# A 4-bit FFN behind a conditioned projection: h stays unscaled, its low halves on the vector engine, and another order of the first tiles

## The diff under test

ScalarE's eight rescales in place go. The high half of every block and of every difference is made by ScalarE with `scale=h_factor`, the low half of every one by the vector engine with the same factor; GpSimd makes none. The differences are taken of the unscaled blocks. The low halves stand in new places of the vector engine's queue, those of T1 to T4 of the second half of the tokens in units 2 and 3. In the phase of units 0 and 1, down sums 5 and 6 of unit 0 move ahead in that queue. The order of the first eight tiles becomes 4, 5, 6, 7, 0, 1, 2, 3, two loads of x are exchanged, and the matmul that spreads the largest value of h goes into the middle of a tile.

```diff
-H_ORDER = (4, 5, 0, 1, 6, 7, 2, 3)
+H_ORDER = (4, 5, 6, 7, 0, 1, 2, 3)
...
-            load_x(nc.sync, 0)
+            load_x(nc.sync, 3)
             load_scales(GATE)
             load_scales(UP)
             load_scales(DOWN)
-            load_x(nc.sync, 3)
+            load_x(nc.sync, 0)
...
-            def hidden_lo(j, which):
-                pool.wait_ge(h_hi_done[j], operand(which))
...
-                nc.gpsimd.tensor_tensor(operand_half(j, 1, which), scaled_of(j, which), operand_half(j, 0, which),
-                                        ALU.subtract).then_inc(h_lo_done[j], 1)
...
             def hidden_hi(j, which):
-                if which in (B11, B21):
-                    nc.scalar.activation(operand_half(j, 0, which), raw_of(j, which), ACT.Copy,
-                                         scale=h_factor[:, j:j + 1]).then_inc(h_hi_done[j], 1)
-                    return
-                if which in (B12, B22):
-                    act.wait_ge(h_scaled_done[j], 1 if which == B12 else 2)
-                else:
+                if which in (T1, T2, T3, T4):
                     act.wait_ge(t_done[j], 4 if j else {T1: 1, T2: 2, T3: 3, T4: 4}[which])
-                nc.scalar.activation(operand_half(j, 0, which), scaled_of(j, which), ACT.Copy).then_inc(h_hi_done[j], 1)
-
-            def rescale(j, which):
...
+                nc.scalar.activation(operand_half(j, 0, which), full_of(j, which), ACT.Copy,
+                                     scale=h_factor[:, j:j + 1]).then_inc(h_hi_done[j], 1)
...
-            for which in (B12, B22):
-                rescale(0, which)
-                hidden_hi(0, which)
+            hidden_hi(0, B12)
+            hidden_hi(0, B22)
...
             def hidden_lo(j, which):
                 dve.wait_ge(h_hi_done[j], operand(which))
+                if j and which == B12:
+                    dve.wait_ge(product_done, products_before(1))
                 nc.vector.scalar_tensor_tensor(
-                    operand_half(j, 1, which), raw_of(j, which), h_factor[:, j:j + 1], operand_half(j, 0, which),
-                    ALU.mult, ALU.subtract).then_inc(h_early_lo_done[j], 1)
+                    operand_half(j, 1, which), full_of(j, which), h_factor[:, j:j + 1], operand_half(j, 0, which),
+                    ALU.mult, ALU.subtract).then_inc(h_lo_done[j], 1)
...
             largest_h(0, 2)
-            scale(0, GATE, 1)
             largest_h(0, 3)
             most_h(0)
+            scale(0, GATE, 1)
             turn(0, GATE, 1)
+            h_across(0)
             shift(0, UP, 0)
-            h_across(0)
             shift(0, UP, 1)
+            h_units(0)
             mask(0, UP)
             scale_units(0, UP)
-            scale(0, UP, 0)
-            h_units(0)
-            turn(0, UP, 0)
             hidden_lo(0, B11)
             hidden_lo(0, B21)
+            scale(0, UP, 0)
+            turn(0, UP, 0)
...
             shift(1, UP, 0)
             add_down(0, 1)
             shift(1, UP, 1)
+            hidden_lo(1, B12)
+            hidden_lo(1, B22)
+            hidden_lo(0, T1)
             mask(1, UP)
             scale_units(1, UP)
             add_down(0, 2)
             difference_of(0, T3)
             inter(1, C11)
             add_down(0, 3)
+            hidden_lo(0, T2)
             inter_lo(1, C11)
             difference_of(0, T4)
             turn(1, UP, 0)
             inter(1, C21)
             add_down(0, 4)
             inter_lo(1, C21)
+            hidden_lo(0, T3)
+            add_down(0, 5)
+            hidden_lo(0, T4)
             turn(1, UP, 1)
             shift(1, DOWN, 0)
             shift(1, DOWN, 1)
             mask(1, DOWN)
             scale_units(1, DOWN)
-            add_down(0, 5)
+            add_down(0, 6)
             difference_of(1, T1)
-            add_down(0, 6)
...
                 for kc in range(KC):
+                    if j == 1 and n == 1 and i == 0 and kc == 2:
+                        spread(h_largest[:, 0:1], 1, h_largest_done, 1, h_top_done)
```

More of the change, by code:

```diff
@@ L76 @@
 SPLIT = {key: n for n, key in enumerate((B11, B21, B12, B22, T1, T2, T3, T4))}
-LATE = {key: n for n, key in enumerate((B12, B22, T1, T2, T3, T4))}
-H_ORDER = (4, 5, 0, 1, 6, 7, 2, 3)
+H_ORDER = (4, 5, 6, 7, 0, 1, 2, 3)
 DIRECT, PRODUCTS, SUMS, QUADS, TILES, OPERANDS = 8, 14, 3, 4, 8, 7
@@ L211, in build @@
         units_ready = sem("units_ready")
-        h_scaled_done = [sem(f"h_scaled_done{j}") for j in range(2)]
         t_done = [sem(f"t_done{j}") for j in range(2)]
         h_hi_done = [sem(f"h_hi_done{j}") for j in range(2)]
-        h_early_lo_done = [sem(f"h_early_lo_done{j}") for j in range(2)]
         h_lo_done = [sem(f"h_lo_done{j}") for j in range(2)]
@@ L282, in difference, with full_of @@
             return raw_of(0, {T1: B12, T2: B22, T3: B11, T4: B21}[which])
-        def scaled_of(j, which):
+        def full_of(j, which):
             return raw_of(j, which) if which in (B11, B12, B21, B22) else difference(which)
@@ L434, in down_lo @@
                     ALU.subtract).then_inc(w_lo_done, 1)
-            def hidden_lo(j, which):
-                pool.wait_ge(h_hi_done[j], operand(which))
-                if j and which == B12:
-                    pool.wait_ge(product_done, products_before(1))
-                nc.gpsimd.tensor_tensor(operand_half(j, 1, which), scaled_of(j, which), operand_half(j, 0, which),
-                                        ALU.subtract).then_inc(h_lo_done[j], 1)
             pool.wait_ge(row_made, 2)
@@ L454, in _ @@
                     scale(0, DOWN, 1)
-                    hidden_lo(0, B12)
-                    hidden_lo(0, B22)
                     scale(1, GATE, 0)
@@ L462, in _ @@
                     sums(1, GATE)
[L463 to L466, removed]
                     scale(1, UP, 0)
@@ L469, in _ @@
                     weights_lo(1, GATE)
-                    hidden_lo(0, T3)
-                    hidden_lo(0, T4)
                     sums(1, UP)
@@ L480, in _ @@
                     scale(i, GATE, 1)
-                    if u == 2:
-                        for which in (T1, T2, T3, T4):
-                            hidden_lo(1, which)
                     sums(i, GATE)
@@ L511, in hidden_hi @@
             def hidden_hi(j, which):
-                if which in (B11, B21):
-                    nc.scalar.activation(operand_half(j, 0, which), raw_of(j, which), ACT.Copy,
-                                         scale=h_factor[:, j:j + 1]).then_inc(h_hi_done[j], 1)
-                    return
-                if which in (B12, B22):
-                    act.wait_ge(h_scaled_done[j], 1 if which == B12 else 2)
-                else:
-                    act.wait_ge(t_done[j], 4 if j else {T1: 1, T2: 2, T3: 3, T4: 4}[which])
-                nc.scalar.activation(operand_half(j, 0, which), scaled_of(j, which), ACT.Copy).then_inc(h_hi_done[j], 1)
-            def rescale(j, which):
[L523 to L526, removed]
+                if which in (T1, T2, T3, T4):
+                    act.wait_ge(t_done[j], 4 if j else {T1: 1, T2: 2, T3: 3, T4: 4}[which])
+                nc.scalar.activation(operand_half(j, 0, which), full_of(j, which), ACT.Copy,
+                                     scale=h_factor[:, j:j + 1]).then_inc(h_hi_done[j], 1)
             def weights_hi(i, kind, stage):
@@ L606, in _ @@
             hidden_hi(0, B21)
-            weights_hi(0, UP, 1)
             keep_half(1, 1, 0)
             keep_half(1, 1, 1)
+            weights_hi(0, UP, 1)
             weights_hi(0, UP, 2)
-            for which in (B12, B22):
-                rescale(0, which)
-                hidden_hi(0, which)
+            hidden_hi(0, B12)
+            hidden_hi(0, B22)
             keep_half(1, 2, 0)
@@ L619, in _ @@
             keep_half(1, 3, 1)
-            rescale(0, B11)
             down_hi(0, 0)
@@ L624, in _ @@
             inter_hi(0, C11)
-            rescale(0, B21)
             inter_hi(0, C21)
@@ L629, in _ @@
             hidden_hi(1, B21)
-            for which in (B12, B22):
-                rescale(1, which)
-                hidden_hi(1, which)
+            hidden_hi(1, B12)
+            hidden_hi(1, B22)
             gelu(0, C12)
@@ L642, in _ @@
             gelu(1, C11)
-            rescale(1, B11)
             weights_hi(1, GATE, 3)
             hidden_hi(0, T3)
-            rescale(1, B21)
             gelu(1, C21)
@@ L823, in difference_of @@
                 if which == T1:
-                    dve.wait_ge(h_scaled_done[j], 3)
-                    dve.wait_ge(h_lo_done[0], 6 if j else LATE[B22] + 1)
+                    dve.wait_ge(h_lo_done[0], 8 if j else 4)
                     nc.vector.tensor_tensor(t1, b12, b11, ALU.subtract).then_inc(t_done[j], 1)
@@ L835, in difference_of @@
                     dve.wait_ge(t_done[j], 2)
-                    dve.wait_ge(h_scaled_done[j], 4)
                     nc.vector.tensor_tensor(t4, b21, t2, ALU.subtract).then_inc(t_done[j], 1)
@@ L923, in _ @@
```

(13 more changed lines are left out.)

## The program it belongs to

```python
def reference(x, itok, cond_w, gate_q, gate_s, up_q, up_s, down_q, down_s):
    # x (32, 64, 512) f32, itok (32,), cond_w (200, 64, 64) f32
    # *_q: two 4-bit codes per int32 word; *_s: one f32 scale per 32 values
    w = cond_w[itok]
    h = jnp.einsum('bct,bcd->bdt', x, w)                 # 2048 tokens x 512
    gate = h @ dequant(gate_q, gate_s).T                 # 2048 x 4096
    up = h @ dequant(up_q, up_s).T
    inter = gelu_tanh(gate) * up
    return x + inter @ dequant(down_q, down_s).T         # (32, 64, 512)
```

## The kernel as it stood

| what | us |
|---|---|
| median of 3 runs (lowest, highest) | 969.85 (968.99, 970.65) |
| the profiled execution's own time, its span | 969.21, 967.4 |
| busy in the span: TensorE, VectorE, ScalarE, GpSimd | 955.2, 738.0, 379.8, 420.3 |
| busy in 90 to 100 us: TensorE; granted clock | 7.16 of 10; 0.83 |
| matmuls in 200 to 930 us; granted clock | 3384 in 730.0, one each 0.216; 1.00 |
| busy in 60 to 90 us: VectorE | 7.62, 9.09 and 8.91 of 10 each |
| busy in 100 to 120 us: VectorE | 17.66 of 20 |

### One profiled run, no edit

How to read it: one execution, slowest core, us unless ns; L and a number is a source line. 1 busy time by engine, 2 the same in 40 slices (tenths; PEclk the granted TensorE clock), 3 DMA queues, 4 the chain that set the end, 5 groups by cost and what they waited for, 6 DMA issues and landing times.

```text
span 967.4 us, 12594 instructions
## 1 busy us (share of the span) xinstructions
PE 955.2 (99%) x4516; PEld 445.6 (46%) x4516; DVE 738.0 (76%) x948; ACT 379.8 (39%) x546; POOL 420.3 (43%) x369
## 2 busy tenths in 40 slices
PE   7998999999999999999999999999999999999998
PEld 7743444444444444444444444444444444444443
DVE  4978787777868778686877768687776868778546
ACT  2583453343434333333443333443333343433321
POOL 5568583442616344261534527144351724536000
PEclk9999999999999999999999999999999999999999
DMA  8401101110100111011011101101110010100013
GB/s 223 77 12 21 15 13 17 19 12 12 24 12 13 13 23 13 12 19 16 13 12 22 15 13 16 21 13 12 18 19 12 13 24 13 12 1 0 1 44 131
DMA packets 143360, 23.92 MB, mean 25 GB/s; under 512 B 138626, under 2 KB 138626, under 8 KB 143298
## 3 DMA queue, kind: packets, MB, share of 16 engines
q1 hardware_dynamic: 142290, 22.60, 13.4%
q0 software_dynamic: 384, 0.39, 0.2%
q10 hardware_dynamic: 624, 0.12, 0.1%
HBM read 18.89 MB, written 4.19 MB: 24 GB/s over the span
## 4 chain that ended last, share of the span: by engine, by line
PE 94%; ACT 2%; DVE 2%; issue 1%; DMA 0%; SPq 0%; DVEq 0%
PE bank L1078 30%; PE bank L1080 30%; PE bank L1079 30%; PE bank L1062 3%; DVE shifted L733 0%; ACT hidden L520 0%; ACT split L584 0%; DVE acc L873 0%; ACT hidden L525 0%; DMA split<-L_cond_weights 0%; ACT hidden L513 0%; DVE h_full L837 0%; DVE h_full L833 0%; ACT w_down L556 0%; DMA who_first<-itok_B 0%
## 5 line engine op out<-in xcount | busy, mean ns | idle before, releaser
L1078 PE MATMUL bank<-hidden,w_hi 128*128 128x512 f16 x888 | 337.6, 380 | 0.0
L1079 PE MATMUL bank<-hidden,w_hi 128*128 128x512 f16 x888 | 337.6, 380 | 0.0
L1080 PE MATMUL bank<-hidden,w_lo 128*128 128x512 f16 x888 | 337.6, 380 | 0.0
L873 DVE SCALAR_TENSOR_TENSOR acc<-bank,down_unit,acc 128x512 f32<-128x512 f32 x256 | 189.6, 741 | 83.7 <-PE bank L1080 82.4
L1078 PE MATMUL bank<-w_down,split 128*128 128x512 f16 x512 | 194.5, 380 | 2.8 <-DVE acc L873 2.8
L1080 PE MATMUL bank<-w_down,split 128*128 128x512 f16 x512 | 194.6, 380 | 0.0
L1079 PE MATMUL bank<-w_down,split 128*128 128x512 f16 x512 | 194.5, 380 | 0.0
L575 ACT ACTIVATE part<-part,gate_unit 128x512 f32<-128x512 f32 x90 | 64.8, 720 | 243.8 <-DVE part L850 243.8
L1078 PEld LDWEIGHTS bank<-hidden,w_hi 128*128 128x128 f16 x888 | 86.9, 98 | 111.1 <-ACT part L563 9.4
L850 DVE TENSOR_TENSOR part<-bank,part 128x1024 f32<-128x1024 f32 x90 | 109.2, 1213 | 34.9 <-PE bank L1080 33.4
L1080 PEld LDWEIGHTS bank<-hidden,w_lo 128*128 128x128 f16 x888 | 87.0, 98 | 105.3 <-issue 0.8
(11 more groups left out here) (95 smaller groups left out, 815.6 us busy)
## 6 DMA issues: line engine op xcount, KB each, us to landing
acc<-x SPq DMA_DIRECT2D x8, 512.0 KB, 5.7
packed<-L_ffn_gate_W_packed SPq DMA_DIRECT2D x64, 64.0 KB
packed<-L_ffn_up_W_packed SPq DMA_DIRECT2D x64, 64.0 KB, 2.0
packed<-L_ffn_down_W_packed SPq DMA_DIRECT2D x64, 64.0 KB, 2.3
out<-acc SPq DMA_DIRECT2D x16, 256.0 KB, 2.0
scales<-L_ffn_gate_scales SPq DMA_DIRECT2D x64, 4.0 KB
scales<-L_ffn_up_scales SPq DMA_DIRECT2D x64, 4.0 KB, 2.0
scales<-L_ffn_down_scales SPq DMA_DIRECT2D x64, 4.0 KB, 2.2
```

The lines of the kernel that those rows point to most:

```text
L873: nc.vector.scalar_tensor_tensor(tile, down_bank(k), down_unit[:, u % 2:u % 2 + 1], tile, ALU.mult, ALU.add).then_inc(acc_done, 1)
L1078: nc.tensor.matmul(ps, a_hi, b_hi, start=(opens and n == 0), stop=False, skip_group_check=True)
L1079: nc.tensor.matmul(ps, a_hi, b_lo, start=False, stop=False, skip_group_check=True)
L1080: made = nc.tensor.matmul(ps, a_lo, b_hi_for_lo, start=False, stop=(n == len(terms) - 1), skip_group_check=True)
```

## Expected

TensorE, working 955.2 of 967.4 us, was taken to bound the kernel. 969.85 - 4.5 (wait in unit 1) + 3.6 (start) + 0.4 (low halves) = 969.3, set at 969.0 us, between 965.3 and 971.8.

## On the chip

The kernel now needs 0.73% more time.

| | us |
|---|---|
| before, median of 4 runs (lowest, highest) | 970.17 (968.99, 970.65) |
| after, median of 4 runs (lowest, highest) | 976.99 (976.14, 977.29) |
| ratio of after to before, 95% interval | 1.0073 (1.0057 to 1.0089) |
| the profiled execution's own time, its span | 977.17, 975.4 |
| busy in the span: TensorE, VectorE, ScalarE, GpSimd | 956.6, 743.2, 373.0, 395.6 |

The account below looks back on a forecast made before the run.

Parts of the forecast that it names:

- the wait in unit 1: TensorE's 2.84 us wait for down sum 5 and 1.7 us of slow clock go: minus 4.5 us.
- The start: Tiles 6 and 7 move to second place; TensorE wants tile 7 at 12.0 us, its block lands at 15.6: plus 3.6 us.
- The low halves: T1 to T4 of the second half fall into units 2 and 3, little vector-engine slack: plus 0.4 us.
- the strongest way to slower: Units 2 and 3: low halves delay down sums, TensorE waits 2.5 us, clock costs 1.7: 973 us; slower by over 0.2%: 0.17.
- the one to faster: At the start, the blocks of tile 7 land in time: 965.2 us; chance of faster by over 0.2%: 0.33.
- GpSimd's relief: GpSimd gives up low halves, which speeds the vector engine's other work; counted within the 0.4 us for units 2 and 3.

## Afterwards

### Why the prediction was wrong

The prediction was 969.0 us, within 965.3 and 971.8 us, and the measured time 976.99 us against 970.17 us before.

The main cause of the measured outcome is that the 4.5 us booked for the wait in unit 1 were not won. Right behind that wait stands a second limit: `inter(1, C22)`, the vector engine's multiplication that empties the bank for TensorE's second up product of unit 2. On the kernel before, with two down sums alone moved, the old wait went and the time was 970.86 us against 970.18. In the changed kernel this step could not come earlier because six low halves, moved from GpSimd to the vector engine, stand ahead of it. With these six reduced from 1.28 us to a copy of 0.42 us, TensorE's wait there was gone and the kernel took 971.66 us, 5.3 us less.

So what the change cost elsewhere stood uncovered. With the order of the first tiles put back, the changed kernel took 973.8 us, 3.2 us less; with the four low halves of units 2 and 3 alone reduced it took 974.6 us, 2.4 us less. Together with the 0.7 us of the moved sums that makes 6.3 of the 6.8 us; the rest is not traced to a cause. With all twelve low halves on the vector engine that the change moved there reduced, the changed kernel took 969.48 us, 7.5 us less. That is what the low halves cost in the vector engine's queue, and not what moving them cost, as this kernel still has GpSimd relieved of them.

**The start: right.** The prediction said that TensorE would come to tile 7 at about 12.0 us, that its last conditioning block would land at 15.6 us, and that these 3.6 us would come back nowhere. TensorE waited 1.50 and 2.14 us for tiles 6 and 7, together 3.64 us, and its first product came 4.10 us later; another 0.46 us went where the stream of small matmuls had to start anew. The run with the old order gained 3.2 us. Its profiled execution waited 1.0 us for a gather and 0.6 us for the largest value of h; waits of this kind, 1.1 and 0.2 us, also stand in the kernel before with the two down sums moved, and none in the profiled execution of the kernel before itself.

**The wait of unit 1: the wait went, the gain did not stay.** The prediction took the 2.84 us of waiting for down sum 5 and 1.7 us of slow clock as 4.5 us won, since TensorE waited for long only there. They were won at that place: the delay against before fell from 4.3 to -0.3 us. This is the step that failed first. Seven microseconds further on TensorE needs `inter(1, C22)`, which began at 102.01 us before, 2.1 us ahead of the up product at 104.13 us. Whatever frees TensorE ahead of it by more than about 1.4 us, the slack left when its 0.70 us are counted, only makes it wait there. With the two down sums alone moved, on the kernel before, a new wait of 3.07 us stood at that product, and the moved sum of 0.74 us, now ahead of the chain that ends in `inter(1, C22)`, had made that step later itself.

**The low halves: left out in unit 1, mis-sized in units 2 and 3.** The prediction put 0.4 us on them, all in units 2 and 3, and counted down sum 5 at about 85 us; it began at 91.50 us. Six of them (1.28 us each, one 1.87 us) stand in unit 1 ahead of the transpose with which the chain to `inter(1, C22)` starts. The vector engine's queue had no room there: it was busy 31.42 of 33.3 us from 64 to 97.3 us, and from 71 to 99 us it shows no idle time at all. The transpose came at 93.35 us instead of 88.64, the chain took its 13.4 us, and TensorE waited 0.34 and 3.07 us with 1.7 us of slow clock behind, 5.1 us in place of the 4.5 us that were saved.

The low halves did not push that transpose far back. Of its 4.7 us of lateness 4.0 us come from the later start, and TensorE shares these. They used up what would have brought it forward: with the six reduced it came at 88.91 us, in spite of the later start. The four of units 2 and 3 cost TensorE another 0.37, 0.55 and 1.46 us of waits; with these four reduced the kernel took 2.4 us less, where the prediction had 0.4 us. The prediction had named something near it as the strongest way to slower, waits of 2.5 us in units 2 and 3 with the slow clock behind them, at 973 us. Those waits came, without a slow clock; what it left out was unit 1. That rival lay outside its own range, which ended at 971.8 us, and so did the one to faster: its 965.2 us, below 965.3, is 965.4 us by its own terms (969.0 - 3.6).

**GpSimd's relief: real, and used up.** GpSimd's low halves went, and its busy time fell from 420.3 to 395.6 us. The vector engine's other work got shorter: its low halves took 21.6 us in all instead of 5.1, and its busy time rose only from 738.0 to 743.2 us. In unit 1, ahead of the transpose, two shifts of packed codes took 0.42 us each instead of 1.69 and 1.68, and the four `inter_lo` (the low halves of the inner result) 4.87 us together instead of 7.28. That is 4.9 us, set against 9.0 us of work put in; most of the rest went into idle time of the queue, which waited 4.3 us there before and 1.8 us after. Not all of the contention went. GpSimd's making of weights met the queue at other places: one `inter_lo` took 2.61 us at 83.11 us where it had taken 1.41, and one low half 1.87 us.

With four low halves moved from ahead of the transpose into the vector engine's idle time of 4.12 us behind it, a low half took 2.12 us instead of 1.28 and GpSimd's `w_row` 2.04 us instead of 1.05. The chain grew from 13.4 to 18.4 us, and the kernel took 978.02 us. The Trainium skill, SBUF — State Buffer, section "SBUF: two separate sides", says that the port pair that VectorE and GpSimd share is an exclusive lock held for a whole instruction, and that a VectorE operation with two SBUF inputs takes it against a GpSimd operation that reads SBUF. The trace agrees in so far as both kinds of instruction here are of that sort and both engines lose time at once, by the numbers just given; that a lock is the cause is not shown by a run.

The sum by laying the two traces against each other, matmul by matmul: 4.1 us at the start, -4.4 us up to 97 us (the wait with its slow clock, -4.6, and 0.2 of small shifts), +5.4 us at the second up product of unit 2 with the slow clock behind, +2.9 us in units 2 and 3, together 8.0 us between the two profiled spans, of which the medians show 6.8 us.

### What to carry to other kernels

A wait that is taken away is worth only the distance to the next limit, so before it is booked as a gain, ask of each later thing that TensorE needs how long ahead of its use it was ready. Where a chain of fixed length over two engines ends at such a thing, what counts is when the chain starts, and work put ahead of its start costs what the queue's idle time there does not take up. An engine's idle time in the middle of such a chain is not free room, if it waits there for an engine with which it contends.

### What the runs showed of the hardware

- The chain over the vector engine and GpSimd kept its length to a few hundredths: from its first transpose to `inter(1, C22)` 13.37 to 13.39 us in seven kernels, while its start moved from 88.42 to 93.35 us. It grew only where four low halves were put into it, to 18.4 us.
- After the wait of 3.07 us in the changed kernel six matmuls still came 0.22 us apart, at a granted clock of 1.00, and then eight 0.43 us apart at 0.50, half the full clock (1.2 instead of 2.4 GHz). Behind a wait of the same 3.07 us the matmuls at half the clock came at once in two other kernels: seven with the order of the first tiles put back, fourteen with the two down sums alone moved. The changed kernel's waits of 1.46 us and less between f16 matmuls left the matmuls behind them at 0.22 us. So the same wait cost from about 1.5 to 2.9 us more in clock.
- A block of 16 KB, issued by ScalarE between 9.0 and 9.8 us while the loads of x and of the scales ran, landed 6.4 us later in the trace before and 6.6 us later in the trace after.
